# Convolution operands stored 57 columns a row, read by each matmul as one contiguous run

## The diff under test

The operands get 57 columns a row: one zero column serves as the right border of a row and the left border of the next. Rows of zeros stand before and after the image for the first convolution, so that no block leaves a row out. Every convolution matmul reads one contiguous run over all its rows, the zero columns too, and writes one contiguous run into its bank: 7 x 57 - 1 = 398 columns, or 8 x 57 = 456 in the first chunk of the first convolution (the count is kept even). The evacuations read 56 of every 57 columns of the bank.

```diff
-PW = W + 2
+PW = W + 1
...
-        xn_hi = cut_r(PAIRS, PW)
-        xn_lo = cut_r(PAIRS, PW)
-        h_hi = cut_r(ODD_PAIRS, PW)
-        h_lo = cut_r(ODD_PAIRS, PW)
+        xn_hi = cut_r(PAIRS + 3, PW)
+        xn_lo = cut_r(PAIRS + 3, PW)
+        h_hi = cut_r(ODD_PAIRS + 1, PW)
+        h_lo = cut_r(ODD_PAIRS + 1, PW)
...
+        def padded(bank, part, a, b):
+
+            return bank[part, a * PW:b * PW].rearrange("p (i w) -> p i w", w=PW)[:, :, 0:W]
...
-            return t[:, j * CP:(j + 1) * CP, 1:1 + W]
+            return t[:, 1 + j * CP:1 + (j + 1) * CP, 1:1 + W]
...
-                o = grid(bank[:, 0:count * W])
-                spans = [(max(first, back - blk), min(first + count, src_hi.shape[1] + back - blk), blk) for blk in range(2)]
-                spans.sort(key=lambda span: span[0] - span[1])
                 last = 2 * 3 * 3 - 1
                 n = 0
-                for a, b, blk in spans:
-                    rows = slice(a - back + blk, b - back + blk)
+                n_col = count * PW - 1
+                n_col += n_col % 2
+                for blk in range(2):
+                    at = (first + blk) * PW
                     for dx in range(3):
                         for half, src in ((1, src_hi), (0, src_lo), (0, src_hi)):
-                            mm = pe.matmul(o[:, a - first:b - first, :], wk[:, n_conv, half, blk, dx, :],
-                                           src[:, rows, dx:dx + W], start=(n == 0), stop=(n == last))
+                            mm = pe.matmul(bank[:, 0:n_col], wk[:, n_conv, half, blk, dx, :],
+                                           src.rearrange("p i w -> p (i w)")[:, at + dx:at + dx + n_col],
+                                           start=(n == 0), stop=(n == last))
                             n += 1
...
-                    src = grid(ps1[k % 2][part, (a - o) * W:(b - o) * W])
+                    src = padded(ps1[k % 2], part, a - o, b - o)
...
-                        dve.scalar_tensor_tensor(s_t[:, (k - 1) % 2, :], ps2[(k - 1) % 2][:, 0:CN], bnc[:, 2:3],
-                                                 xb[:, (k - 1) % 2, :], ALU.mult, ALU.add).then_inc(s_done, 1)
+                        dve.scalar_tensor_tensor(grid(s_t[:, (k - 1) % 2, :]), padded(ps2[(k - 1) % 2], slice(0, P), 0, CP),
+                                                 bnc[:, 2:3], grid(xb[:, (k - 1) % 2, :]), ALU.mult, ALU.add
+                                                 ).then_inc(s_done, 1)
```

More of the change, by code:

```diff
@@ L73 @@
 UNIT = STOK // 2
-OPERAND_WORDS = 2 * (PAIRS + ODD_PAIRS) * PW + 2 * 2 * 2 * 3 * P + 8 * CN + 4 * P
+OPERAND_WORDS = 2 * (PAIRS + ODD_PAIRS + 4) * PW + 2 * 2 * 2 * 3 * P + 8 * CN + 4 * P
 WORK_WORDS = SLOTS_B * STOK - OPERAND_WORDS
@@ L500, in group_var, with conv @@
                           start=True, stop=True).then_inc(gn_var, 1)
-            def conv(bank, src_hi, src_lo, n_conv, first, count, back):
-                o = grid(bank[:, 0:count * W])
-                spans = [(max(first, back - blk), min(first + count, src_hi.shape[1] + back - blk), blk) for blk in range(2)]
-                spans.sort(key=lambda span: span[0] - span[1])
+            def conv(bank, src_hi, src_lo, n_conv, first, count):
                 last = 2 * 3 * 3 - 1
                 n = 0
-                for a, b, blk in spans:
-                    rows = slice(a - back + blk, b - back + blk)
+                n_col = count * PW - 1
+                n_col += n_col % 2
+                for blk in range(2):
+                    at = (first + blk) * PW
                     for dx in range(3):
                         for half, src in ((1, src_hi), (0, src_lo), (0, src_hi)):
-                            mm = pe.matmul(o[:, a - first:b - first, :], wk[:, n_conv, half, blk, dx, :],
-                                           src[:, rows, dx:dx + W], start=(n == 0), stop=(n == last))
+                            mm = pe.matmul(bank[:, 0:n_col], wk[:, n_conv, half, blk, dx, :],
+                                           src.rearrange("p i w -> p (i w)")[:, at + dx:at + dx + n_col],
+                                           start=(n == 0), stop=(n == last))
                             n += 1
@@ L525, in conv1 @@
                 need(pe, h_h, g - 1)
-                conv(ps1[k % 2], xn_hi, xn_lo, 0, ODD_START[c], ODD_COUNT[c], 1).then_inc(c1_done, 1)
+                conv(ps1[k % 2], xn_hi, xn_lo, 0, ODD_START[c], ODD_COUNT[c]).then_inc(c1_done, 1)
             def turn(it, last):
@@ L543, in turn @@
                         need(pe, s_done, g - 1)
-                        conv(ps2[k % 2], h_hi, h_lo, 1, c * CP, CP, 0).then_inc(c2_done, 1)
+                        conv(ps2[k % 2], h_hi, h_lo, 1, c * CP, CP).then_inc(c2_done, 1)
                     if began(it, k, T_LAG) and k - T_LAG < SLOTS:
```

## The program it belongs to

```python
x = x + conv_block(group_norm(x))     # below
t = tokens(x)
t = t + attention(layernorm(t))
t = t + recurrent(layernorm(t))       # y = sigmoid(wx_t + y @ V.T), over all pixels

def conv_block(x):                    # each conv: 3x3, stride 1, padding 1, 64 -> 64 channels
    out = relu(bn1(conv3x3(x, w1)))
    out = bn2(conv3x3(out, w2))
    return relu(out + x)
```

## Baseline

| | |
|---|---|
| time, median of 3 runs | 1247.55 us (1246.46 to 1247.96) |
| the profiled execution's own time | 1246.26 us |
| its span | 1244.4 us |
| TensorE busy | 1177.2 us, 95% |
| VectorE busy | 1040.8 us, 84% |
| ScalarE busy | 703.8 us, 57% |
| GpSimd busy | 637.4 us, 51% |
| share of TensorE in the chain that ended last | 86% |
| of it the convolution matmuls, line 516 | 68% |
| convolution matmuls, 4608 | 891.9 us busy, 347 ns mean |

### Its profile

How to read it: one execution, slowest core, us unless ns; L and a number is a source line. 1 busy time by engine, 2 the same in 40 slices (tenths; PEclk the granted TensorE clock), 3 DMA queues, 4 the chain that set the end, 5 groups by cost and what they waited for, 6 DMA issues and landing times.

```text
span 1244.4 us, 20116 instructions
## 1 busy us (share of the span) xinstructions
PE 1177.2 (95%) x6145; PEld 1112.0 (89%) x6145; DVE 1040.8 (84%) x1372; ACT 703.8 (57%) x1441; POOL 637.4 (51%) x562
## 2 busy tenths in 40 slices
PE   5999999999999999999999999999999997999870
PEld 4999999999999999999999999999999996665540
DVE  5688888888888888888888888888889888998768
ACT  3555666555666555665555555555656553776530
POOL 3455555454545455545454545455545451059991
PEclk9999999999999999999999999999999998999885
DMA  9243444444444444444545454545452327939997
GB/s 144 50 75 70 79 71 76 76 76 75 77 77 77 77 77 77 77 77 77 128 77 124 78 126 80 118 82 117 81 121 56 95 57 248 334 116 367 420 393 307
DMA packets 363183, 156.03 MB, mean 125 GB/s; under 512 B 351712, under 2 KB 352640, under 8 KB 361088
## 3 DMA queue, kind: packets, MB, share of 16 engines
q1 hardware_dynamic: 362016, 154.96, 51.7%
q10 hardware_dynamic: 1120, 0.50, 0.2%
HBM read 78.35 MB, written 77.07 MB: 125 GB/s over the span
## 4 chain that ended last, share of the span: by engine, by line
PE 86%; DVE 4%; POOL 4%; ACT 2%; DMA 2%; issue 1%; SPq 0%; DVEq 0%; ACTq 0%
PE bank L516 68%; PE bank L602 5%; PE bank L539 2%; PE bank L550 2%; PE bank L556 2%; PE bank L549 2%; PE bank L540 2%; PE bank L554 2%; PE bank L555 2%; POOL wxB L798 1%; POOL wxA L798 1%; DVE wxB L995 1%; DMA wxB<-wx_scratch 1%; ACT wxB L719 1%; POOL extra L798 1%
## 5 line engine op out<-in xcount | busy, mean ns | idle before, releaser
L516 PE MATMUL bank<-operands 128*128 128x392 f32 (+2 forms) x4608 | 891.9, 347 | 1.3 <-POOL operands L744 1.3
L516 PEld LDWEIGHTS bank<-operands 128*128 128x128 f32 x4608 | 842.7, 188 | 8.8 <-issue 1.9
L948 DVE RECIPROCAL extra<-extra 128x392 f32<-128x392 f32 x128 | 332.2, 2595 | 106.8 <-ACT extra L694 106.4
L759 POOL TENSOR_TENSOR operands<-extra,operands 128x392 fp32r<-128x392 f32 x128 | 138.8, 1084 | 305.2 <-ACT operands L677 305.2
L666 ACT ACTIVATE work<-bank,extra 64x56 f32<-64x56 f32 (+2 forms) x192 | 110.3, 574 | 164.1 <-PE bank L516 163.6
L759 POOL TENSOR_TENSOR operands<-work,operands 128x392 fp32r<-128x392 f32 x128 | 132.3, 1033 | 114.6 <-DVE operands L913 114.6
L677 ACT ACTIVATE extra<-bank 128x392 f32<-128x392 f32 x128 | 63.6, 497 | 207.6 <-PE bank L550 207.6
L751 POOL TENSOR_TENSOR operands<-work,operands 128x392 fp32r<-128x392 f32 (+1 forms) x128 | 126.6, 989 | 90.4 <-ACT operands L666 88.9
L929 DVE BATCH_NORM_STATS2 extra<-work 128x392 f32 (+1 forms) x128 | 117.2, 916 | 14.1 <-DVE work L922 11.1
L744 POOL TENSOR_TENSOR operands<-work,operands 128x392 fp32r<-128x392 f32 x128 | 120.6, 965 | 12.0 <-ACT operands L650 12.0
L908 DVE SCALAR_TENSOR_TENSOR work<-extra,work 128x392 f32<-128x392 f32 x128 | 106.6, 833 | 13.3 <-DVE extra L901 10.6
(11 more groups left out here) (103 smaller groups left out, 1162.6 us busy)
## 6 DMA issues: line engine op xcount, KB each, us to landing
work<-x SPq DMA_DIRECT2D x64, 392.0 KB, 6.3
t_scratch<-work SPq DMA_DIRECT2D x256, 98.0 KB, 2.4
wx_scratch<-work SPq DMA_DIRECT2D x64, 392.0 KB, 5.8
wxB<-wx_scratch SPq DMA_DIRECT2D x9, 1568.0 KB, 13.2
wxA<-wx_scratch SPq DMA_DIRECT2D x7, 1568.0 KB, 9.1
wxB<-t_scratch SPq DMA_DIRECT2D x14, 784.0 KB, 10.8
wxA<-t_scratch SPq DMA_DIRECT2D x14, 784.0 KB, 9.0
out<-wxB SPq DMA_DIRECT2D x14, 784.0 KB, 7.2
```

The costliest lines, as they stand in the source:

```text
L516: mm = pe.matmul(o[:, a - first:b - first, :], wk[:, n_conv, half, blk, dx, :], src[:, rows, dx:dx + W], start=(n == 0), stop=(n == last))
L759: pool.tensor_tensor(lo[:, n, :], whole[:, n, :], f32(hi[:, n, :]), ALU.subtract).then_inc(signal, 1)
L948: dve.reciprocal(rs_t[:, k % 2, :], sd_t[:, k % 2, :]).then_inc(rs_done, 1)
```

## On the chip

The kernel now needs 0.64% more time.

The changed kernel takes 1255.11 us (median of 4 runs, 1254.73 to 1257.61) against 1247.55 us before: the ratio is 1.0064, with a 95% interval of 1.0052 to 1.0076. It is slower by about 7.6 us.

The account below looks back on a forecast made before the run. TensorE was taken to bound the convolution stage. Added columns (+0.80 to +0.87 us an image) less row breaks (0.75 us) left +1.5 to +4 us over 32 images: forecast 1249.5 us, range 1241 to 1259 us.

Parts of the forecast that it names:

- TensorE alone counts: Convolution stage: TensorE, busy 100.00 of 100 us against VectorE's 85.95, sets the pace, so only the matmuls' cost matters.
- the cost of the added columns: Convolution matmuls: streaming 1,908 more gap and border-row columns an image adds 0.80 to 0.87 us an image.
- the saving: Convolution matmuls: contiguous reads remove the breaks between rows, 5.2 ns in each of 144 matmuls, 0.75 us an image.
- the price borrowed from the neighbours: Contiguous matmuls at lines 549 to 556: 179 ns per 392 columns, taken as the convolutions' price after the change.
- The start: Before the convolutions: filling the slightly larger buffers with zeros delays the start by some tenths of a microsecond at most.

## Review

### Why the prediction was right about the path and missed the size

**What made the kernel slower.** The rows of zeros at the images' borders, which the changed kernel streams and the kernel before left out. With these rows alone left out again, and all the rest of the change kept, the kernel took 1241.26 us instead of 1255.11: they cost 13.9 us, or 14.7 us with each of the two taken against the kernel before that ran beside it. The narrower pitch gave 7.0 us back: the kernel before with only its pitch changed from 58 to 57 took 1241.31 us against 1248.31 beside it; the operands' place in SBUF, which moves with the pitch, does not explain that, as moving it alone gave 1250.06 us. The contiguity that the change was built on, with the gap columns that it has to stream, moved nothing: without border rows 1241.26 us with it and 1241.31 without it, with border rows 1255.11 and 1253.91. Together that is -7.0 + 14.7 and about nothing, 7.7 us where 7.6 were measured.

**Right: TensorE alone counts.** The prediction put the whole change on the price of the convolution matmuls. TensorE was busy for all of the window from 500 to 600 us before and after, at a granted clock of 1.00, the 2.4 GHz level. An image took 31.53 us before and 31.78 us after, every second one 32.01 and 32.26 us, and 32 times that difference is 8.0 us. (The prediction took the shorter image for all 32; its differences do not depend on that.) The evacuation by VectorE kept its mean of 540 ns with gaps in its source.

**Right: the cost of the added columns.** The prediction gave 0.80 to 0.87 us an image for 1,908 more columns. The runs give 0.46 us for the 1,008 of the border rows (31.78 us an image with them, 31.32 without) and 0.36 us for the 900 of the gaps (31.78 with them, 31.42 with the runs cut to 392 and 448 columns), 0.82 us in all; with the long images counted in, the gaps take 0.40 us and the sum is 0.86 us.

**Wrong: the saving.** The prediction took 0.75 us an image for the row breaks, from 5.2 ns a matmul between row-by-row convolutions (184.2 ns) and their contiguous neighbours (179 ns). The measured saving is 0.57 us: from the 31.53 us before to 31.42 us with runs cut to the columns of before, and the 0.46 us of border rows that those 31.42 still hold; with the long images counted in it is 0.61 us. This is the mis-sized term. The step that failed in it is the price borrowed from the neighbours: cut to the same 392 columns, the convolutions took 3.25 us for 18, 180 to 181 ns each and not 179. They did become as cheap as their neighbours, but the neighbours' price had moved: from start to start, the mean of the five single matmuls (lines 549 to 556 before) over the images between 60 and 980 us is 178.7 ns before, 180.9 ns beside the cut runs and 180.2 ns in the changed kernel. Why it moved is open. 1.0 to 1.5 ns over 144 matmuls is 0.14 to 0.2 us an image, 5 to 7 us in the whole. The time forecast was 1249.5 us, a net of +0.05 to +0.12 us an image; it came out at +0.25. A difference of two terms of about 0.8 us each was stated to a few hundredths of a microsecond, when one nanosecond in the convolutions' price moves it by 0.14 us. The outcome lay inside the range of 1241 to 1259 us thanks to the width of the range and not to the sum; the time forecast, within 0.2% of before, did not come, and slower by over 0.2%, which came, had been given the same chance of 0.38.

**Not seen: what the saving is made of.** The prediction thought of breaks between rows as something that contiguity takes away. The pitch, the words from the start of one stored row to the next, of 59, 58 and 57 with the same columns gave 31.88, 31.53 and 31.35 us an image. A step of the pitch is 864 words passed over an image (144 matmuls with six gaps on average), so a word costs (31.88 - 31.35) / 1,728 = 0.31 ns on average, 0.41 ns from 59 to 58 and 0.21 ns from 58 to 57. The single steps are rough, since with the pitch the operands' place moves, and moving it alone by 342 words made an image 0.08 us longer. At a pitch of 57 it is (31.82 - 31.42) / 882 = 0.45 ns: the 0.40 us between the kernel with contiguity alone undone and the one with its runs cut, over the 882 words that the former skips. A streamed column costs 0.46 / 1,008 = 0.46 ns in the border rows and 0.36 / 900 = 0.40 ns in the gaps (0.44 ns with the long images counted in). At a pitch of 57 a zero that is skipped costs as much as one that is streamed, so turning the one into the other could not pay; only having fewer zeros between the rows did. Why TensorE's reads behave so is not shown by these runs.

The Trainium skill, "TensorE: Matmul & The Clock Gate", in the section "Wait — 56ns, not 53.3ns?", gives warm back-to-back matmuls as their columns at 2.4 GHz and about 2.5 ns on top; for 392 columns that makes 166 ns, an estimate from that page. The traces here do not agree for these fp32r matmuls: 179 to 181 ns for contiguous reads at a granted clock of 1.00.

**The start.** Nothing slower than some tenths of a microsecond was expected there. The filling with zeros grew from 5.72 to 6.00 us on GpSimd, as thought. The first convolution matmul came at 21.13 us in place of 19.96, as VectorE's first statistics, which wait for the load of the first image, began at 10.84 us in place of 9.65, and the first 72 took 15.19 us in place of 13.74; the same 72 took 13.63 to 15.20 us in the other kernels told of here, and the two profiled spans differ by 8.9 us in all. What sets this was not tried.

### What to carry to other kernels

Count what a changed layout makes TensorE read in total, streamed and skipped, before counting access patterns: here a contiguous run over padding cost as much as reading around it, and the padding itself was the price. Shrinking the pitch and leaving out the rows that hold only zeros are separate choices from contiguity; with the pitch of 57 and without these rows, read row by row, the kernel was about 7 us faster than before (1241.3 us) instead of slower. And where a forecast is the small difference of two near-equal terms, a price from a neighbouring instruction has to be known to better than a nanosecond, or the range has to say so.

### What the runs showed of the hardware

- A word passed over between two rows of a matmul's moving operand (the one that is streamed) costs 0.31 ns on average over pitches of 57 to 59 (rows of 56 fp32r words), and 0.45 ns at 57 against contiguous runs of as many columns, where a streamed column costs 0.40 to 0.46 ns; matmuls of 398 contiguous columns and of 7 rows of 56 with one word between them took the same 182 to 183 ns.
- GpSimd's subtraction of the squares has a mean of 1084 ns before and 939 ns after over the whole run. In the kernel before with only its padded operands moved it is 926 ns in the window from 100 to 1000 us, where it was 1080 before, and at the pitch of 59 it is 925 ns. Where tiles lie that the operation does not touch changed its time by a seventh; it is off the critical path here, and the cause is open.
